# One accumulator instead of two for scattered expert outputs, and a rebuilt closing stage, in a Mamba plus mixture-of-experts kernel

### Which function is being tuned?

```python
x = x + _layernorm(mamba_block(_layernorm(x)))
h = _layernorm(x)
# _L0_ffn_ref(h): 4096 tokens, 64 experts, each token goes to 6 of them
topk_w, topk_idx = jax.lax.top_k(softmax(h @ gate_w.T), 6)      # weights are then normalised
buf = zeros((E, C, D)).at[se, pos_c].add(h[st])                 # rows of each expert
eo = einsum('ecf,edf->ecd', silu(g) * u, w_down)                # 256 -> 176 -> 256 per expert
gathered = eo[se, pos_c] * (sw * valid)[:, None]
y = zeros_like(h).at[st].add(gathered)                          # scatter-add to the tokens
x = x + _layernorm(y + shared_swiglu(h))
```

### What was edited?

Both parities add into one `y_rows`. Before the stores of expert e, POOL waits until all stores of expert e-1 have landed (`par` is 0 or 1, so the count is that of the other parity's semaphore). One accumulator fewer is filled with zeros. In the closing stage POOL's sum of the two accumulators is gone, `yb` and `cacc` and `cn` exist four times, the statistics have columns of their own for every batch, and VectorE finishes batch i-2 after it has combined batch i. The shared expert's remaining units are placed by `units_at`.

```diff
+YB = 4
+FB = 4
-    gpsimd=dict(y_sum=1, y_rs=3),
+    gpsimd=dict(y_rs=3),
-        yb = [sbb(f"yb{i}", [P, 2, TPB, DM]) for i in range(2)]
-        rest = [sbb(f"rest{i}", [P, TPB, DM]) for i in range(2)]
-        cacc, cn = ([sbb(f"{n}{i}", [P, TPB, DM]) for i in range(2)] for n in ("cacc", "cn"))
+        yb = [sbb(f"yb{i}", [P, TPB, DM]) for i in range(YB)]
+        cacc, cn = ([sbb(f"{n}{i}", [P, TPB, DM]) for i in range(FB)] for n in ("cacc", "cn"))
...
-        y_rows = [nc.dram_tensor(f"y_rows{i}", [YROWS, DM], FP32, kind="Internal").ap() for i in range(2)]
+        y_rows = nc.dram_tensor("y_rows", [YROWS, DM], FP32, kind="Internal").ap()
...
+        def units_at(i):
+            return [u for u in range(EARLY, NB + 1) if max(0, 3 * (u - EARLY) - 5) == i]
...
             def scatter_of(d):
                 e, m, r = d
                 par = r % 2
...
-                wait(pool, sc_y[par], half((e, m, r))[1] * (MAIN * 16))
-                q = pool.snap(n_ws[par])
-                wait(pool, sc_w[par], (q + 1) * 16)
+                wait(pool, sc_y[1 - par], (half((e, m, r))[1] + par) * (MAIN * 16))
+                q = pool.snap(n_ws[1 - par])
+                wait(pool, sc_w[1 - par], (q + 1) * 16)
                 def store(src, idx, j, done):
-                    pool.indirect_dma_start(y_rows[par], bass.IndirectOffsetOnAxis(ap=idx[:, j:j + 1], axis=0),
+                    pool.indirect_dma_start(y_rows, bass.IndirectOffsetOnAxis(ap=idx[:, j:j + 1], axis=0),
                                             src[:, j, :], None, bounds_check=YROWS - 1, oob_is_err=True,
                                             compute_op=ALU.add).then_inc(done, 16)
...
-            def total(b):
-                wait(pool, ld_y[b % 2], (b // 2 + 1) * 32)
-                need(pool, "y_acc", b - 2, 1)
-                y = yb[b % 2]
-                pool.tensor_tensor(rest[b % 2][:], y[:, 0], y[:, 1], ALU.add).then_inc(S["y_sum"], 1)
...
             def combine(b):
-                need(dve, "y_sum", b)
+                dve.wait_ge(ld_y[b % YB], (b // YB + 1) * 16)
                 need(dve, "s_keep", b)
-                need(dve, "y_rs", b - 1)
-                need(dve, "y_cn", b - 2)
-                c = cacc[b % 2]
-                v.tensor_tensor(c[:], rest[b % 2][:], hT_all[:, :, bass.ts(b, SEQ)], ALU.add).then_inc(S["y_acc"], 1)
+                if b >= FB:
+                    need(dve, "y_cn", b - FB)
+                c = cacc[b % FB]
+                v.tensor_tensor(c[:], yb[b % YB][:], hT_all[:, :, bass.ts(b, SEQ)], ALU.add).then_inc(S["y_acc"], 1)
...
+            for i in range(NB + 2):
+                for u in units_at(i):
+                    if u < NB:
+                        shared_hid(u)
+                if i < NB:
+                    if i == 0:
+                        phase_b_over(dve)
+                    combine(i)
+                if 0 <= i - 2 < NB:
+                    finish(i - 2)
```

More of the change, by code:

```diff
@@ L111, in build @@
         ld_x0, ld_x1, ld_w, ld_small, ld_c = (sem("ld_" + n) for n in "x0 x1 w small c".split())
-        st_x, st_y = sem("st_x"), pair("st_y")
+        st_x, st_y = sem("st_x"), sem("st_y")
         sc_x = [sem(f"sc_x{r}") for r in range(HRING)]
-        ld_gu, ld_dn, ld_xg, sc_y, ld_y, st_out = (
-            pair(n) for n in "ld_gu ld_dn ld_xg sc_y ld_y st_out".split())
+        ld_gu, ld_dn, ld_xg, sc_y = (pair(n) for n in "ld_gu ld_dn ld_xg sc_y".split())
+        ld_y = [sem(f"ld_y{i}") for i in range(YB)]
+        st_out = pair("st_out")
         const_pool, const_dve, const_act = sem("const_pool"), sem("const_dve"), sem("const_act")
@@ L224, in build @@
         experts.close()
-        yb = [sbb(f"yb{i}", [P, 2, TPB, DM]) for i in range(2)]
-        rest = [sbb(f"rest{i}", [P, TPB, DM]) for i in range(2)]
-        cacc, cn = ([sbb(f"{n}{i}", [P, TPB, DM]) for i in range(2)] for n in ("cacc", "cn"))
-        c_st, c_mv, c_ve, c_nm, c_rs, c_nb = (sbb("c_st", [P, TPB, 6]), sbb("c_mv", [P, TPB, 2]),
-                                              *(sbb(n, [P, TPB]) for n in "c_ve c_nm c_rs c_nb".split()))
-        c_nc = sbb("c_nc", [P, TPB])
+        yb = [sbb(f"yb{i}", [P, TPB, DM]) for i in range(YB)]
+        cacc, cn = ([sbb(f"{n}{i}", [P, TPB, DM]) for i in range(FB)] for n in ("cacc", "cn"))
         fin = [sbb(f"fin{i}", [P, TPB, DM]) for i in range(2)]
+        c_st = [sbb(f"c_st{i}", [P, TPB, 6]) for i in range(2)]
+        c_mv = sbb("c_mv", [P, NT // P, 2])
+        c_ve, c_nm, c_rs, c_nb, c_nc = (sbb(n, [P, NT // P]) for n in "c_ve c_nm c_rs c_nb c_nc".split())
         pb.close()
@@ L381, in _ @@
                              ).then_inc(st_x, 16)
-            for q in range(2):
-                sp.dma_start(y_rows[q].rearrange("(s p) c -> p s c", p=P),
-                             blank[:, 0:1, 0:DM].to_broadcast([P, YROWS // P, DM])).then_inc(st_y[q], 16)
+            sp.dma_start(y_rows.rearrange("(s p) c -> p s c", p=P),
+                         blank[:, 0:1, 0:DM].to_broadcast([P, YROWS // P, DM])).then_inc(st_y, 16)
             def load_gate_up(e, m, par):
@@ L419, in _ @@
             sp.wait_ge(st_x, NE * 16)
-            for q in range(2):
-                sp.wait_ge(st_y[q], 16)
+            sp.wait_ge(st_y, 16)
             for e in range(2):
@@ L459, in load_y @@
             def load_y(b):
[L460 to L463, removed]
+                if b >= YB:
+                    need(sp, "y_acc", b - YB, 1)
+                sp.dma_start(yb[b % YB][:], y_rows[bass.ts(b, SEQ), :].rearrange("(t p) d -> p t d", p=P)
+                             ).then_inc(ld_y[b % YB], 16)
             def store_out(b):
@@ L470, in _ @@
             phase_b_over(sp)
-            load_y(0)
-            load_y(1)
+            for b in range(YB):
+                load_y(b)
             for b in range(NB):
-                if b + 2 < NB:
-                    load_y(b + 2)
+                if b + YB < NB:
+                    load_y(b + YB)
                 store_out(b)
             for q in range(2):
-                sp.wait_ge(st_out[q], (NB // 2 + 1) * 16)
+                sp.wait_ge(st_out[q], NB // 2 * 16)
         @block.gpsimd
@@ L483, in _ @@
             start(pool, "gpsimd")
-            for q in range(2):
-                pool.sem_inc(st_out[q], 16)
             pool.memset(blank[:, :, 0:TOK], 0.0)
@@ L607, in _ @@
                 pool.dma_start(dummy[i][:], x_rows[1 + i * P:1 + (i + 1) * P, 0:2]).then_inc(sc_w[i], 16)
-                pool.wait_ge(st_y[i], 16)
+            pool.wait_ge(st_y, 16)
             pool.sem_inc(t_free, 1)
@@ L653, in _ @@
             phase_b_over(pool)
-            def total(b):
-                wait(pool, ld_y[b % 2], (b // 2 + 1) * 32)
-                need(pool, "y_acc", b - 2, 1)
-                y = yb[b % 2]
-                pool.tensor_tensor(rest[b % 2][:], y[:, 0], y[:, 1], ALU.add).then_inc(S["y_sum"], 1)
-            total(0)
             for b in range(NB):
-                if b + 1 < NB:
-                    total(b + 1)
+                cols = bass.ts(b, TPB)
                 need(pool, "y_acc", b)
-                need(pool, "y_cn", b - 1)
-                pool.tensor_tensor(c_rs[:], c_ve[:], neghalf[:], ALU.pow).then_inc(S["y_rs"], 1)
+                pool.tensor_tensor(c_rs[:, cols], c_ve[:, cols], neghalf[:], ALU.pow).then_inc(S["y_rs"], 1)
                 need(pool, "y_rs", b, 1)
-                pool.tensor_tensor(c_nb[:], c_nm[:], c_rs[:], ALU.mult).then_inc(S["y_rs"], 1)
+                pool.tensor_tensor(c_nb[:, cols], c_nm[:, cols], c_rs[:, cols], ALU.mult).then_inc(S["y_rs"], 1)
                 need(pool, "y_rs", b, 2)
-                pool.tensor_tensor(c_nc[:], c_nb[:], c_all[:, bass.ts(b, TPB)], ALU.subtract).then_inc(S["y_rs"], 1)
+                pool.tensor_tensor(c_nc[:, cols], c_nb[:, cols], c_all[:, cols], ALU.subtract).then_inc(S["y_rs"], 1)
         @block.tensor
@@ L1275, in normed @@
                 need(act, "y_rs", b)
-                need(act, "y_fin", b - 2)
+                if b >= FB:
+                    need(act, "y_fin", b - FB)
                 for t in range(TPB):
[L1278 to L1291, removed]
+                    at = b * TPB + t
+                    f(cn[b % FB][:, t], cacc[b % FB][:, t], ACT.Identity, bias=c_nc[:, at:at + 1],
+                      scale=c_rs[:, at:at + 1]).then_inc(S["y_cn"], 1)
+            for i in range(NB + 2):
+                for u in units_at(i):
+                    if u < NB:
+                        shared_silu(u)
+                    if u > EARLY:
+                        shared_keep(u - 1)
+                if 0 <= i - 1 < NB:
+                    normed(i - 1)
         @block.vector
@@ L1318, in moments @@
                 need(dve, item, base, n + 4)
-                v.tensor_scalar(ve[:], mv[:, :, 1], EPS, None, ALU.add).then_inc(S[item], 1)
+                v.tensor_scalar(ve, mv[:, :, 1], EPS, None, ALU.add).then_inc(S[item], 1)
```

(29 more changed lines are left out.)

### What does the profiler show before the change?

The page is one execution under the profiler, slowest core; times in us unless marked ns, Lnnn a source line. Parts: engine busy times, 40 slices in busy tenths (PEclk is TensorE's granted clock), DMA queues, the critical chain, the costliest instruction groups (busy, mean ns, idle before and its releaser), DMA issues.

```text
span 1208.8 us, 22360 instructions
## 1 busy us (share of the span) xinstructions
PE 1056.5 (87%) x5681; PEld 803.2 (66%) x5698; DVE 649.0 (54%) x1829; ACT 553.7 (46%) x1196; POOL 767.5 (63%) x698
## 2 busy tenths in 40 slices
PE   3999999999999788994999999999999999998410
PEld 3788888777778667883667666666756666666310
DVE  2789999999999742112323443432324333332454
ACT  2888888777888534221223333322323332331222
POOL 4244438878888777773446876763675866766453
PEclk9999999989999889997999999999989999998755
DMA  9999999311121223334768998996887998985443
GB/s 327 414 415 414 415 407 325 117 60 63 65 72 61 77 88 126 131 131 144 174 154 187 221 218 207 209 222 134 195 182 178 207 235 175 215 187 70 155 156 108
DMA packets 136419, 230.86 MB, mean 191 GB/s; under 512 B 14880, under 2 KB 113312, under 8 KB 136224
## 3 DMA queue, kind: packets, MB, share of 16 engines
q1 hardware_dynamic: 94528, 168.88, 41.7%
q0 software_dynamic: 41824, 61.21, 25.6%
HBM read 91.58 MB, written 138.44 MB: 190 GB/s over the span
## 4 chain that ended last, share of the span: by engine, by line
PE 44%; issue 4%; POOL 3%; DVE 2%; DMA 1%; DVEq 0%; ACT 0%; SPq 0%; POOLq 0%; ACTq 0%
PE bank L679 25%; PE bank L971 8%; PE bank L976 6%; PE bank L682 5%; POOL c_rs L667 1%; POOL rest L659 1%; DVE cacc L1594 1%; DVE c_st L1313 1%; DMA y_rows<-eo,rowid 0%; DMA xg<-x_rows 0%; POOL c_nb L669 0%; DMA yb<-y_rows 0%; POOL c_nc L671 0%; POOL x_rows L540 0%; POOL y_rows L624 0%
## 5 line engine op out<-in xcount | busy, mean ns | idle before, releaser
L624 POOL DMA_INDIRECT y_rows<-eo,rowid x220 | 341.1, 1551 | 205.1 <-issue 97.6
L679 PE MATMUL bank<-xgT,we_all 128*128 128x384 f32 (+1 forms) x1104 | 299.9, 426 | 4.0 <-DVE xgT L1536 3.1
L679 PEld LDWEIGHTS bank<-xgT,we_all 128*128 128x128 f32 x1104 | 176.8, 188 | 94.7 <-issue 9.0
L540 POOL DMA_INDIRECT x_rows<-hx,slot_i x192 | 197.9, 1030 | 57.1 <-issue 53.2
L679 PE MATMUL bank<-xT,win 128*128 128x256 f32 x640 | 152.4, 386 | 0.0
L1545 DVE TENSOR_TENSOR hid<-sg,bank 128x512 f32<-128x512 f32 x64 | 44.0, 688 | 174.6 <-PE bank L679 174.6
L679 PEld LDWEIGHTS bank<-xT,win 128*128 128x128 f32 x640 | 119.0, 194 | 14.5
L1337 DVE SCALAR_TENSOR_TENSOR acc<-bank,convp,acc 128x253 f32<-128x253 f32 (+2 forms) x288 | 116.1, 472 | 5.5 <-ACT acc L1107 5.5
L1255 ACT ACTIVATE eo<-bank,wrow 128x256 f32<-128x256 f32 x128 | 53.7, 471 | 135.7 <-PE bank L976 116.6
L971 PE MATMUL bank<-we_all,hid 128*128 128x256 f32 x440 | 106.2, 381 | 2.1 <-DVE eo L1566 2.1
L971 PEld LDWEIGHTS bank<-we_all,hid 128*128 128x128 f32 x440 | 83.8, 191 | 28.2 <-issue 2.5
(11 more groups left out here) (199 smaller groups left out, 1781.6 us busy)
## 6 DMA issues: line engine op xcount, KB each, us to landing
x_rows<-we_all SPq DMA_DIRECT2D x64, 963.0 KB, 25.0
xg<-x_rows SPq DMA_DIRECT2D x64, 481.5 KB, 3.9
we_all<-in_we SPq DMA_DIRECT2D x64, 368.0 KB
y_rows<-we_all SPq DMA_DIRECT2D x2, 4864.0 KB, 46.6
we_all<-in_we SPq DMA_DIRECT2D x64, 128.0 KB
yb<-y_rows SPq DMA_DIRECT2D x32, 256.0 KB, 3.0
we<-in_we SPq DMA_DIRECT2D x128, 48.0 KB
xg<-x_rows SPq DMA_DIRECT2D x28, 160.5 KB, 4.2
```

The costliest lines, as they stand in the source:

```text
L540: pool.indirect_dma_start(x_rows, bass.IndirectOffsetOnAxis(ap=slot_i[f % HRING][:, k:k + 1], axis=0), hx[f % HRING][:, k // TOPK, :], Non ...
L624: pool.indirect_dma_start(y_rows[par], bass.IndirectOffsetOnAxis(ap=idx[:, j:j + 1], axis=0), src[:, j, :], None, bounds_check=YROWS - 1, ...
L679: return nc.tensor.matmul(out, lhsT, rhs, start=first, stop=last)
```

### How fast was the old version?

| what | value |
|---|---|
| time, median of 3 (lowest to highest) | 1216.78 us (1212.31 to 1216.88) |
| time of the profiled execution | 1210.49 us |
| its span in the trace | 1208.8 us |
| busy share of the span: PE / PEld / DVE / ACT / POOL | 87 / 66 / 54 / 46 / 63 % |
| line 624 (POOL's scatter-adds) busy | 341.1 us in 220 instructions |
| first and last of these start at | 583.8 and 1115.0 us |

### What happened to the run time?

New time over old: 1.0744, so slower.

| | before | after |
|---|---|---|
| median (lowest to highest) | 1214.55 us (1201.02 to 1216.88) | 1300.84 us (1295.88 to 1301.5) |
| ratio | | 1.0744, 95% interval 1.0681 to 1.0806 |
| profiled execution, span | 1208.8 us | 1294.2 us |
| POOL's first store of an expert result starts | 583.8 us | 570.6 us |
| last such store has landed | 1118.7 us | 1242.9 us |

By the two traces the span grew by 85.4 us: 137.4 us in the expert stage, less 38.8 us in the closing stage, less 13.2 us by which the expert stage began earlier.

What follows compares the result with a forecast made beforehand. The prediction took POOL's stores plus a serial landing as the new bound: 115 us lost in the expert stage minus 28 us saved in closing, about 85 us slower, 1300 us, range 1225 to 1360.

Steps and rivals of the forecast that it cites:

- The bound moves from TensorE to a chain of landings: Expert stage: TensorE bounds before, some 8.3 us per expert; after, POOL does, with stores plus one landing, some 10.2 us.
- the ring of four: Expert stage: the ring of four results cannot hide POOL's lower rate, so 64 experts take about 650 us.
- The cycle: POOL's round per expert: 4.5 us of stores, about 5.3 us landing, about 0.35 us restart; some 10.2 us.
- restart: Expert stage: POOL needs about 0.35 us to start again after an expert's last store has landed.
- The time between an expert's first and last store: Expert stage: an expert's last store starts about 4.5 us after its first, from 3.44 stores of 1.55 us each.
- The landing lies between its bounds: Expert stage: the last store's landing takes about 5.3 us, between 3.69 us without loads and 6.1 us.
- the upper bound: Expert-stage landing: 6.1 us from the source view where matched; DMA engines 91% busy put the landing nearer this figure.
- The strongest counter-case: Expert stage: landings near 3.7 us, cycle 8.5 us, 12 us lost against 28 saved, about 1200 us; faster 0.09.
- The closing stage: End of kernel: VectorE sets the pace, 3.5 us per batch with waits, 56 us instead of 80; some 28 us saved.
- the 0.5 us of waits: Closing stage: waits raise VectorE's batch from 3.0 us of work to 3.5 us.
- The sum: Whole kernel: 115 us lost minus 28 us saved, about 85 us slower, near 1300 us.
- The smaller filling: Zero filling of the accumulators: half of it goes, off the path.

### Why was the prediction right on the time, and where two of its terms were off?

**The main cause.** The kernel became slower because POOL now has to wait for the landing of each expert's last scatter-add before it may start the next expert's first. With that wait alone put into the kernel before, two accumulators and old closing stage kept, the time rose from 1212.87 to 1343.54 us, by 130.7 us; with two accumulators, the old wait and the new closing stage, which then read one accumulator alone and left the odd experts' share out, it fell by 44.6 us, to 1168.27 us. The sum of the two, 86 us, is what the whole change costs (1214.55 to 1300.84 us), each part known to about 11 us. The single table in DRAM is not the cause: with two tables and the new wait the stage from first to last store took 673.4 us, with one table 668.6 us, and stores landed in a median of 4.9 us in both.

**The bound moves from TensorE to a chain of landings: right.** The prediction had TensorE as the bound before, at 8.3 us per expert, and POOL's stores plus one landing after. In the trace after, the 668.6 us from first to last store are 162 steps between stores that follow each other directly, of 1.854 us, and 63 gaps of 5.844 us with a landing in them: 300 + 368 us. The waits for a free result buffer, 313 us on ScalarE, show that the ring of four could not hide it. Four buffers let TensorE run ahead; they don't raise the rate at which they are emptied.

**The cycle: right in kind, 0.3 us per expert short.** The prediction took 5.3 us of landing and 0.35 us of restart, the latter from no row. The chain shows a restart of 0.85 to 1.05 us (at its shortest 1214.13 to 1214.98 us), from which the mean landing is 4.8 to 5.0 us, an estimate, beside the view's median of 4.9 us. The landing was set a little too long and the restart less than half as long as it is. The time between an expert's first and last store was also short, 4.5 us against 300 / 64 = 4.7 us, since the six extra stores of experts with over 512 tokens were not counted. The stage took 672 us to the last landing, against about 650 us forecast: this term was mis-sized by some 22 us.

**The landing lies between its bounds: right, but the upper bound was misread.** The prediction set 5.3 us between the 3.69 us of the very last store and 6.1 us, which it took for the landing under full load. The 6.1 us are the median of the six extra stores alone. The view of these six in the kernel before shows the same three figures as the view of all stores, and the trace tells the landing of no other:

```profile
L624 POOL DMA_INDIRECT y_rows<-t_out,t_row x6: 1549/1552/1569, 641.5 to 922.0; - x6
...
DMA to landing us min/median/max: 5.8/6.1/6.3
```

With the old wait and the new closing stage the trace tells the landing of 34 stores, with a median of 5.1 us (3.8 to 6.4), against 4.9 us in the changed kernel. So the landing under the dense traffic was not near 6.1 us, the thinner traffic took little off it, and that 5.3 us came out close is partly luck.

The strongest counter-case was that landings drop to 3.7 us in thinner traffic, which would have made the kernel faster. In some rounds they did: of the 56 gaps between experts up to 1170 us, ten took under 4.9 us, a landing of at most some 4.0 us, and the others 5.08 to 8.17 us; the seven gaps behind them, as the loads ran out, took 4.63 to 4.99 us. The DMA view of single rounds points to the loads. Behind the store at 948.1 us, which landed within 3.8 us, SyncE's queue moved 0.06 MB until the landing; behind the one at 1161.6 us, which took 5.90 us, 1.20 MB. That the loads stretch the landing is what these rounds suggest; no run took the loads away.

The Trainium skill, page "DMA: Bandwidth & Descriptors", section "Anatomy of one DMA — SWDGE (gpsimd) path", puts a DMA that GpSimd issues at about 2.0 us fixed plus bytes over 436 GB/s, which for one 128 KB store is an estimate of 2.3 us. The trace shows more where nothing else is loaded: 3.68 us from the start of POOL's instruction. Without the instruction's 1.55 us it is 2.13 us, near the estimate, but the fixed part on this page of the Trainium skill counts the setup in. The same page of the Trainium skill, section "Latency and other measured facts", says that lighter load on the memory makes the fixed part smaller; the direction agrees with the rounds above, and for this stage the measured 3.7 to 6.3 us decide.

**The closing stage: right in kind, under-sized.** The prediction gave VectorE 3.5 us per batch and 28 us back. The trace shows 2.54 us per batch, without gaps, and the stage went from 90.1 to 51.3 us, 38.8 us less. The 3.0 us of work had been read from a stretch in which VectorE also did the shared expert's units and in which its small operations ran beside POOL's sum, and the 0.5 us of waits did not come. The prediction laid the old 9.91 us per two batches on POOL's sum and the handshakes, and passed over a wait that its trace shows: ahead of its 16 additions POOL stood idle for 37.2 us in all until the loaded rows had landed, as here (the wait in brackets):

```profile
1145.25 1.26 POOL L659 TENSOR_TENSOR rest<-yb 128x512 f32<-128x512 f32 x1 [3.06 <-DMA yb<-y_rows]
```

In the new order of work the four buffers are what takes this wait away: with two, and POOL's sum still out, the stage took 96.7 us, because the load of a batch was issued only after an earlier one had been finished, and each batch waited 3 us for it.

**The sum: close, partly by offsetting misses.** By the traces, 22 us too little loss and 11 us too little gain leave 11 us, and the first stage ended 13 us earlier in the execution traced after, which the prediction had not reckoned with. That the median came within 1 us of the forecast is luck. The smaller filling does not explain the lead: with a second table filled again the first expert store still came at 572.3 us, and in other executions, with one fill or two, it came at 584 to 587 us. Whether the second fill costs something in the median (1310.82 us with it, 1300.84 us without) stays open.

### What carries over to other kernels?

When a wait for a DMA moves from two steps back to one step back, put the whole cycle together: issue of all transfers, landing of the last one under the load of that stage, and the restart behind it, and compare it with the pace of the present bound; here 10.5 us against 8.3. A busy share cannot answer this, since a serial landing is idle time on every engine and a slack TensorE can look busy at a lower clock. Of the two parts of this change only the closing stage gained. Its deeper buffers do not need the serial wait, but its leaving out of POOL's sum needs the single table; how much of the 44.6 us a kernel with two accumulators and a second addition would keep was not measured.

### What was not expected of the hardware?

While POOL's 128x512 addition runs, a small VectorE instruction can take far longer. Two instructions of the same line and size in the closing stage of the kernel before, from the timeline (start us, us, engine, line), the first beside POOL's addition, the second not:

```profile
1139.13 1.26 POOL L659 TENSOR_TENSOR rest<-yb 128x512 f32<-128x512 f32 x1 [1.40 <-DMA yb<-y_rows]
...
1139.73 0.69 DVE L1319 TENSOR_SCALAR c_ve<-c_mv 128x2 f32<-128x2 f32 x1
...
1144.19 0.17 DVE L1319 TENSOR_SCALAR c_ve<-c_mv 128x2 f32<-128x2 f32 x1
```

The first starts 0.60 us into POOL's addition and ends at 1140.42 us, 0.03 us after it. Six of the 16 instructions of this line in the closing stage started while such an addition ran; they took 0.68 to 1.09 us, each until 0.02 to 0.03 us after the addition's end, and the other ten took 0.17 us. The mean of this line fell from 417 to 170 ns when POOL's addition was out. The first stage, which the change hardly touches, ends some 14 us earlier in some executions than in others; its cause stays open.
